# ScalarE's order in a linear-attention step: split of x and placing of the v pairs in front of relu and exp

### Which function is being tuned?

```python
qkv = x @ w_qkv                        # q, k, v: (B, N, 16, 16)
q = elu(rope(q) * SCALE) + 1.0
k = elu(rope(k) * SCALE) + 1.0
def step(carry, qkv_t):                # scan over the N tokens
    kv = kv + einsum('bhd,bhm->bhdm', kt, vt)
    ks = ks + kt
    denom = maximum(einsum('bhd,bhd->bh', qt, ks), 1e-06)
    out_t = einsum('bhd,bhdm->bhm', qt, kv) / denom[..., None]
x = layernorm(x + out @ w_out)
W1, W2 = compose(fc1_logits, fc1_A, fc1_B), compose(fc2_logits, fc2_A, fc2_B)
out = layernorm(x + gelu(x @ W1) @ W2)
```

### Which lines change?

In ScalarE's program for a step, `features(t + 2)` (relu and exp) stands behind `split_x(t + 4)` and `spread_v(t - 1)`, where it stood in front of them. Everything else, the waits inside each function among it, is as it was.

```diff
             def step(t):
-                if has(t, 2):
-                    features(t + 2)
                 if has(t, 4):
                     split_x(t + 4, (t + 4) % XRING, loads_of(t + 4))
                 if has(t, -1):
                     spread_v(t - 1, (t - 1) % 2)
+                if has(t, 2):
+                    features(t + 2)
                 if has(t, 0):
                     move_q(t)
                     move_v(t, t % 2)
```

### Where does the old version spend its time?

One profiled execution on the slowest core, in us unless ns is written; L12 is line 12 of the kernel. 1 busy time (PEld: TensorE's weight loads), 2 busy tenths in 40 slices (PEclk: granted clock), 3 DMA queues, 4 the chain that ended last, 5 costly groups with the idle time before them and its releaser, 6 DMA issues.

```text
span 940.9 us, 35190 instructions
## 1 busy us (share of the span) xinstructions
PE 881.6 (94%) x14264; PEld 758.7 (81%) x14264; DVE 671.0 (71%) x1505; ACT 557.1 (59%) x1294; POOL 346.5 (37%) x408
## 2 busy tenths in 40 slices
PE   3899999999998999999699999999999999999996
PEld 2688888888887888888577998888888888888885
DVE  5788888788887887878456657666666666666664
ACT  3678778787877787787456554444444444444441
POOL 3577777777777777766330000000000000000000
PEclk8899999999999999999899999999999999999999
DMA  5422222222222222221189841111111111111101
GB/s 164 114 68 58 66 60 66 60 64 62 64 67 59 59 66 58 66 54 26 41 208 222 226 123 46 45 45 45 45 45 45 45 45 45 45 45 45 45 25 44
DMA packets 45672, 66.27 MB, mean 70 GB/s; under 512 B 5732, under 2 KB 39140, under 8 KB 45540
## 3 DMA queue, kind: packets, MB, share of 16 engines
q1 hardware_dynamic: 45540, 64.36, 24.3%
HBM read 39.18 MB, written 8.39 MB: 51 GB/s over the span
## 4 chain that ended last, share of the span: by engine, by line
issue 61%; POOL 16%; ACT 15%; PE 4%; DMA 1%; DVE 1%; POOLq 0%; SPq 0%; ACTq 0%; DVEq 0%
POOL scratch L326 8%; POOL qT L346 5%; ACT v_pairs L417 4%; ACT scratch L432 4%; POOL w_hl L337 4%; ACT qT_heads L463 3%; ACT w_hl L398 2%; PE psum L839 2%; ACT qT_heads L462 1%; PE psum L916 1%; DMA slot<-w_qkv 1%; DMA xT_in<-xT 1%; PE psum L938 0%; PE psum L881 0%; PE psum L894 0%
## 5 line engine op out<-in xcount | busy, mean ns | idle before, releaser
L839 PE MATMUL psum<-wqkv_hl,w_hl 128*128 128x512 f32 (+1 forms) x1536 | 346.9, 374 | 12.5 <-DVE wqkv_hl L586 10.0
L839 PEld LDWEIGHTS psum<-wqkv_hl,w_hl 128*128 128x128 f32 x1536 | 263.1, 190 | 59.3 <-issue 12.3
L553 ACT ACTIVATE split_store<-psum 128x512 fp32r<-128x512 f32 x128 | 76.7, 600 | 203.3 <-PE psum L839 203.1
L1092 PE MATMUL psum<-w_hl,split_store 128*128 128x512 f32 x512 | 179.5, 396 | 0.0
L388 POOL TENSOR_TENSOR rstd<-var,exponent 128x4 f32<-128x4 f32 x16 | 16.1, 1007 | 440.7 <-DVE var L657 440.7
L1094 PE MATMUL psum<-w_hl,split_store 128*128 128x256 f32 x512 | 141.9, 277 | 0.0
L807 DVE TENSOR_TENSOR split_store<-scratch,split_store 128x512 fp32r<-128x512 f32 x128 | 88.6, 692 | 60.9 <-ACT scratch L557 60.8
L1092 PEld LDWEIGHTS psum<-w_hl,split_store 128*128 128x128 f32 x512 | 96.0, 188 | 21.6
L668 DVE TENSOR_TENSOR scores_sb<-psum,const_sb 128x1024 f32<-128x1024 f32 x64 | 78.4, 1225 | 30.0 <-PE psum L916 30.0
L1029 PE MATMUL psum<-split_store 128*128 128x256 f32 (+1 forms) x576 | 94.6, 326 | 5.1 <-DVE split_store L743 5.1
L1029 PEld LDWEIGHTS psum<-split_store 128*128 128x128 f32 x576 | 83.1, 193 | 16.4 <-DVE split_store L743 5.3
(11 more groups left out here) (97 smaller groups left out, 1478.1 us busy)
## 6 DMA issues: line engine op xcount, KB each, us to landing
slot<-factors SPq DMA_DIRECT2D x64, 320.0 KB, 4.4
xT_in<-xT SPq DMA_DIRECT2D x64, 128.0 KB, 3.2
stream<-x SPq DMA_DIRECT2D x64, 128.0 KB, 3.1
v_parts<-v_parts SPq DMA_DIRECT2D x128, 64.0 KB
scratch<-stream SPq DMA_DIRECT2D x16, 512.0 KB, 2.9
out<-stream SPq DMA_DIRECT2D x16, 512.0 KB, 2.9
slot<-w_qkv SPq DMA_DIRECT2D x2, 384.0 KB, 4.2
slot<-w_out SPq DMA_DIRECT2D x1, 256.0 KB, 5.0
```

The lines of the kernel that those rows point to most:

```text
L553: copy(hT_hl[:, 0, f, :], bank[f % RING], ACT.Gelu_apprx_tanh)
L839: product = mm(to, left[a], right[b], start=start and first and i == 0, stop=(last and i == 2) or not start, skip_group_check=not start)
L1092: mm(to.rearrange("p (a n) -> p a n", a=2), high, w2_hl[:, :, f, :], start=(f == 0), stop=True, skip_group_check=True)
```

### What were the times without the change?

| | |
|---|---|
| median of three runs | 942.14 us (940.87 to 944.41) |
| profiled execution, its own time | 942.7 us |
| its span in the trace | 940.9 us |
| busy over the span: TensorE, VectorE, ScalarE, GpSimd | 881.6, 671.0, 557.1, 346.5 us |
| busy in 140 to 240 us, inside the attention, in the same order | 95.32, 83.87, 79.92, 73.93 us of 100 |
| granted TensorE clock in 140 to 240 us | 1.00 of full speed |

### What was predicted before the run?

ScalarE's chain and GpSimd's sums were taken to bound the 6.67 us step, TensorE close underneath at 6.36. A 6.48 us step saves 0.19, over about 60 steps 11 us: 942 - 11 = 931 us, range 921 to 947.

### Faster or slower?

New time over old: 1.0081, so slower.

| | before | after |
|---|---|---|
| median of five runs | 943.21 us (940.87 to 944.41) | 950.63 us (946.50 to 953.62) |
| ratio to before | 1 | 1.0081 (95% interval 1.0060 to 1.0102) |
| profiled execution, its span | 942.7, 940.9 us | 946.5, 944.7 us |
| busy: TensorE, VectorE, ScalarE, GpSimd | 881.6, 671.0, 557.1, 346.5 us | 877.9, 671.0, 558.7, 345.1 us |

The change costs 0.8%. The profiled execution after is the fastest of its five, so its trace shows about half of the loss.

A forecast was written before the change was run, and what follows sets the result against it.

The forecast's parts named there:

- the bound of before: Attention step before: ScalarE's chain from relu to v, with GpSimd's sums behind it, sets about 6.67 us a step.
- the new loop: Attention after the change: swap, placing, relu, exp, moves of q and v; 3.54 us plus 2.5 to 3.15, so 6.04 to 6.69.
- the landing, as one number: Swap of v in the attention: its semaphore follows 2.5 to 3.15 us behind the move of v.
- The way to the other side: Swap lands 3.4 us behind v; relu, exp and q queue behind the placing; 6.94 us a step, about 958 us; slower 0.18.
- what the freed chain was worth: ScalarE's chain behind relu loses 1.14 us; the likeliest step is 6.48 us, 0.19 less, 11 us over about 60 steps.

### Why was the prediction wrong?

**What it said.** Two operations, the split of x and the placing of the v pairs, leave ScalarE's chain from relu to the move of v for the 1.17 us in which ScalarE waits for the rope sum. The placing then waits early for the swap of v, two transfers that SyncE's queue sends as soon as v is moved; that closes a new loop of 3.54 us and the swap's landing. With a landing of 2.5 to 3.15 us the step falls from 6.67 to about 6.48 us, close above TensorE's own work, and the time to 931 us. It rose from 943.2 to 950.6 us.

**The main cause of the loss** is that everything behind the placing on ScalarE (relu, exp, the moves of q and v, and so the next swap) now waits for the swap's last packet: 67.4 us of waits in 57 steps, where the order before had none. With that wait taken out and the new order kept (the placing took the v of the tile before, whose swap was sent a step earlier) the kernel took 943.75 us, 0.9997 of before. With the placing alone in front, so that the split of x lengthens the same loop, it took 970.4 us; with the split alone in front, which waits for no transfer, 937.7 us, 0.6% less than before.

**Right: the bound of before and the new loop.** The chain of ScalarE and GpSimd does set the step before: with TensorE's small products drawn together (those of 64 columns made half or a quarter as many of 128 or 256) and the old order kept, nine of ten steps still took 6.64 to 6.65 us. The new loop has the size forecast: steps on time take 6.10 us with a landing of 2.50, so the rest of the loop is 3.60 us, 3.54 forecast. (That most of the loop's range, 6.04 to 6.69 us, lay under TensorE's 6.36 us was not so: half of it did.)

**Wrong, first: the landing, as one number.** It was read off the bursts of one step, whose data end 2.2 us behind the issue, with 0.3 to 0.95 us added. That fits half of the steps: 31 of 60 placings start 2.5 to 2.7 us behind the issue. The other 29 start 3.2 to 4.3 us behind it, and a burst does not show this, since all but one or two of the packets are in time. The mean landing is 3.12 us, the upper end of what was assumed, where the likeliest step of 6.48 us stands for 2.9 us; and the loop runs at the mean: 3.60 + 3.12 = 6.72 us, 6.73 measured. The same holds with the placing alone in front (3.90 + 3.21 = 7.11, measured 7.12) and with fewer instructions on TensorE (3.60 + 3.02 = 6.62, measured 6.59). So the loop at its mean was no shorter than the step before, 6.69 us. In the trace after, the loss came on top: two steps of 8.37 and 9.81 us, in which TensorE stood 1.82 and 1.48 us waiting for instructions (behind the second its granted clock fell to 0.50), are 3.2 us longer than the loop gives, and steps 2 to 61 got 3.1 us longer in all. The other four executions took 3.7 to 7.1 us more than this one; what lengthened them is not shown. The way to the other side that the prediction named, a landing of 3.4 us in every step, was the right mechanism; it came in half of the steps. Before, the placing came some 4.3 us behind the issue, behind nearly every late landing too; it hid the spread of the landings, at a cost of 0.83 us in the chain.

**Wrong, second: what the freed chain was worth.** TensorE's work was put at 6.36 us, 0.31 under the step of before, and that is about right (6.30). But the 0.3 us a step were taken as gain, and where the step nears TensorE's work, TensorE's waits for its own instructions fill them. Its waits for instructions in the scores' products were, in 40 to 440 us before:

```profile
PE psum L916 <- issue: 7.5, 10, 1.3
```

With the split alone in front they were 12.8 us, and 12.6 us without the landing's wait. That the room before had hidden the rest is argued from this, not shown. Without the landing's wait undisturbed steps took 6.30 us, but the mean was 6.65 and the kernel 943.75 us, no faster than before, where steps of 6.1 us would have given about 908. Of the some 21 us by which 60 steps exceed 6.30 us each, 14.0 are TensorE's waits for instructions, and an estimated 5 more are the 10.2 us in which its granted clock was 0.50. Draw TensorE's small products together as well, and the same order without the landing's wait takes 912.7 us: undisturbed steps hardly change (6.23 us), but no such wait and no fall of the clock is left in steps 2 to 61, and the mean is 6.20 us.

| median us | order of before | changed order | changed order, no wait for the landing |
|---|---|---|---|
| TensorE as it is | 943 to 944 | 950.6 | 943.8 |
| TensorE's small products drawn together | 936.5 | 938.5 | 912.7 |

The landing's wait costs 950.6 - 943.8 = 6.8 us with TensorE as it is and 938.5 - 912.7 = 25.8 us where TensorE leaves room: two limits lie close together, and each hides most of what the other costs.

**What is shown of the late landings, and what is not.** In 26 of the 29 late steps a fetch of a 16 KB block of TensorE's instructions began 0.9 to 1.75 us behind the swap's issue, just ahead of the second transfer's packets; in none of the 31 steps on time did one. The delay goes with the fetch's length: these 26 fetches took 0.88 to 1.70 us, 1.17 in the mean, the landings came 1.26 us later than the 2.51 us of a step on time, and the correlation of the two is 0.79. That the blocks are TensorE's follows from their count, which fell from 87 to 52 in the attention when 80 of some 186 recorded products a step were cut. But with 52 blocks there were still 22 late landings, where 15 or fewer were forecast, so the proof by removal is weak. The coincidence held there too (17 of the 22 late steps, none of the 38 on time) and with the placing alone in front (23 of 32, none of 28). What delays the late steps without such a fetch stays open.

### What carries over to other kernels?

An idle stretch in front of an operation is not free room for one that waits for a transfer: in an engine's order, everything behind that operation inherits every landing of the transfer, the late ones with the others. Before moving such a wait forward, read from the trace how long after the issue the consumer starts now, and count with the mean over many steps, late landings among them, not with where one burst ends. And before counting a shortened chain as time, look what the next engine has left: here TensorE was 0.35 us a step behind the chain that was cut, and its instruction waits used that up.

### What did the runs show of the hardware?

A fetch of instructions shares the DMA engines with the data. In one late step after the change a 16 KB block took 1.3 us of one engine within the 2 us behind the swap's issue, and the second of its transfers, 64 KB, landed some 1.5 us late. The Trainium skill says (DMA: Bandwidth & Descriptors, Queues, rings and completion order) that each DMA engine takes turns between the queues a packet at a time; the trace agrees in that one block delays the swap by about its own length, 1.26 us for 1.17 us in the mean of 26 late steps.

TensorE waited for its instructions, which I had not counted as a limit: 12.6 us in 15 waits of up to 2.0 us in the scores' products of 64 columns, in the run without the landing's wait. The profile names no releaser for such waits; that they are for instructions is read from the fetches: all 17 of TensorE's waits of this kind in the attention of that run, and all 12 before the change, ended 1.2 to 1.6 us behind the end of a 16 KB fetch. The Trainium skill (Runtime: NRT & Kernel Launch, Instruction fetch mechanics) has the blocks of 16 KB and calls the cost of crossing one "mostly hidden"; here, with products this small, the waits show that it was not.

One such wait in that run cost far more than itself, by the timeline and then the windows (us, then busy us of PE, PEld, DVE, ACT and POOL with their counts, the granted clock of TensorE, DMA share, GB/s):

```profile
284.74 0.51 PE L921 MATMUL psum<-qT_heads,kT 32*64 32x64 f32 x12 [2.02 <-issue]
```

```profile
270.00:280.40 10.40, 10.40 (x230) 9.15 (x226) 8.91 (x18) 8.33 (x22) 7.99 (x11) 1.00 0.23 67
280.40:284.70 4.30, 2.33 (x149) 1.99 (x149) 2.02 (x6) 3.71 (x10) 3.89 (x5) 0.95 0.33 91
284.70:288.40 3.70, 3.66 (x21) 2.85 (x21) 2.94 (x6) 0.16 (x1) 0.88 (x2) 0.50 0.04 12
```

After TensorE had stood for 2.02 us its granted clock was 0.50 (1.2 instead of 2.4 GHz) through the next 3.7 us, and the step took 10.7 us where an undisturbed one took 6.3. Of the two next longest waits of that run, the one of 1.83 us was followed by a fall to 0.50 too, the one of 1.77 us was not.
